# A new order of the loop turn in a fused attention and MLP kernel, with the feature banks divided between ScalarE and VectorE

**Profiler page.** How to read it: one execution, slowest core, us unless ns; L and a number is a source line. 1 busy time by engine, 2 the same in 40 slices (tenths; PEclk the granted TensorE clock), 3 DMA queues, 4 the chain that set the end, 5 groups by cost and what they waited for, 6 DMA issues and landing times.

```text
span 1576.4 us, 33173 instructions
## 1 busy us (share of the span) xinstructions
PE 1456.9 (92%) x12928; PEld 895.3 (57%) x12928; DVE 945.8 (60%) x2124; ACT 671.4 (43%) x1156; POOL 301.1 (19%) x542
## 2 busy tenths in 40 slices
PE   5699999999999999999999999999999999999987
PEld 3464746557474564746557474564746556474554
DVE  3674656747466583656747466584666747466563
ACT  2526163361724526164361724527154361724521
POOL 4311030401304031040401304021040401304010
PEclk8699999999999999999999999999999999999999
DMA  3000000000000000000000000000000000000000
GB/s 115 1 2 14 3 27 2 16 13 15 14 2 28 1 15 14 2 27 2 15 15 15 14 2 28 1 15 14 2 27 2 15 15 15 14 2 14 1 15 14
DMA packets 21943, 22.54 MB, mean 14 GB/s; under 512 B 3112, under 2 KB 21416, under 8 KB 21800
## 3 DMA queue, kind: packets, MB, share of 16 engines
q1 hardware_dynamic: 21536, 20.26, 4.0%
q10 hardware_dynamic: 264, 0.00, 0.0%
HBM read 11.86 MB, written 8.39 MB: 13 GB/s over the span
## 4 chain that ended last, share of the span: by engine, by line
issue 73%; POOL 16%; PE 6%; ACT 1%; DVE 1%; POOLq 1%; DMA 0%; SPq 0%; DVEq 0%
POOL xn L363 3%; PE fring L880 3%; POOL xres L374 2%; POOL rn_t L356 2%; POOL rn L360 2%; POOL y L385 2%; POOL rn_t L358 2%; POOL rn_t L354 2%; POOL y L388 1%; PE ring L838 1%; POOLq L115 1%; ACT feat L475 1%; PE fring L892 1%; ACT feat L483 1%; POOL w L395 0%
## 5 line engine op out<-in xcount | busy, mean ns | idle before, releaser
L880 PE MATMUL fring<-h,w 128*128 128x512 f16 x2048 | 482.8, 388 | 1.4
L880 PEld LDWEIGHTS fring<-h,w 128*128 128x128 f16 x2048 | 196.3, 99 | 275.8 <-issue 40.3
L592 DVE SCALAR_TENSOR_TENSOR h<-fring,h 128x512 f16<-128x512 f32 x192 | 130.0, 689 | 294.9 <-ACT h L420 293.7
L636 DVE TENSOR_TENSOR probs<-ring,causal 128x512 f32<-128x512 f32 x256 | 161.5, 677 | 130.8 <-PE ring L931 130.8
L385 POOL TENSOR_TENSOR y<-y,mv 128x512 f32<-128x512 f32 x30 | 31.9, 1062 | 1062.7 <-DVE rs L535 1062.7
L420 ACT ACTIVATE h<-fring 128x512 f16<-128x512 f32 x192 | 117.6, 613 | 203.4 <-PE fring L880 184.5
L838 PE MATMUL ring<-wqkv_sb,xT 128*128 128x512 f32 (+1 forms) x512 | 175.3, 492 | 26.2 <-issue 24.2
L931 PE MATMUL ring<-feat 64*128 64x128 f32 x2048 | 167.2, 295 | 30.7 <-DVE feat L743 19.7
L475 ACT ACTIVATE feat<-ring,cst 128x512 f32<-128x512 f32 x256 | 179.2, 799 | 8.0 <-PE ring L916 8.0
L931 PEld LDWEIGHTS ring<-feat 64*128 64x128 f32 x2048 | 132.8, 191 | 62.7 <-issue 36.7
L483 ACT ACTIVATE feat<-feat,cst 128x512 f32<-128x512 f32 x256 | 165.7, 756 | 0.0
(11 more groups left out here) (114 smaller groups left out, 1751.3 us busy)
## 6 DMA issues: line engine op xcount, KB each, us to landing
x_land<-in_x SPq DMA_DIRECT2D x16, 512.0 KB, 4.8
out<-y SPq DMA_DIRECT2D x16, 512.0 KB, 2.9
h<-in_k SPq DMA_DIRECT2D x1, 1024.0 KB, 8.0
wqkv_sb<-in_Wqkv SPq DMA_DIRECT2D x1, 768.0 KB, 6.3
h<-in_k SPq DMA_DIRECT2D x1, 512.0 KB, 5.4
bqkv_sb<-in_bqkv SPq DMA_DIRECT2D x1, 384.0 KB, 6.9
om<-in_omega SPq DMA_DIRECT2D x16, 4.0 KB, 3.5
wout_sb<-in_Wout SPq DMA_DIRECT2D x1, 256.0 KB, 2.7
```

The source lines that it names most:

```text
L592: stt(dst, bank, 0.0 if relu else X_SCALE, hi, ALU.max if relu else ALU.mult, ALU.subtract).then_inc(taken, 1)
L636: tt(probs[:, 2 * half + odd, :, :], ring[n % RING][:, :].rearrange("p (h t) -> p h t", h=4), causal[:, :].unsqueeze(1).to_broadcast([P, 4 ...
L880: ins = mm(fring[n % F_RING][:, :], w1[:, k, m * P:(m + 1) * P], h0[:, k, part, :], start=(k + part == 0), stop=(k == HT - 1 and part == 1))
```

**Starting point.**

| | before |
|---|---|
| median of three runs | 1579.79 us (1578.1 to 1580.46) |
| the profiled execution: its time | 1578.13 us |
| its span | 1576.4 us |
| PE busy | 1456.9 us (92%) |
| DVE busy | 945.8 us (60%) |
| ACT busy | 671.4 us (43%) |
| POOL busy | 301.1 us (19%) |
| mean granted TensorE clock | 0.972 of full speed |

**Computes.**

```python
def features(x):                       # x: B, H, T, 16
    xn = x / maximum(norm(x), 1e-12)
    proj = einsum('bhtd,rhdm->rbhtm', xn, omega)
    arg = clip(proj * sqrt(2 s) - s, -20.0, 20.0)
    return exp(arg) / sqrt(M) * sqrt(quad_weights)      # R * M = 64 features
q, k, v = split(x @ Wqkv + bqkv)
qf, kf = features(q), features(k)
# in chunks of 128 tokens, with the running sums kv and ksum
ctx = qf . cumsum(kf v);  den = maximum(qf . cumsum(kf), 1e-6)
x = layernorm(x + (ctx / den) @ Wout + bout)
h = relu(s0 * concat(x, -x) @ sign(k0)) * 2
h = relu(s1 * h @ sign(k1)) * 2
out = layernorm(x + s2 * h @ sign(k2))
```

**Patch.**

1. The feature banks are divided. ScalarE still takes banks 0 and 1 of each group of four as before (scaled Relu from PSUM, then Exp, then VectorE's clamp). For banks 2 and 3 VectorE does the scale and the addition from PSUM and a clip in place, and ScalarE the Exp; these need no clamp behind it.
2. The second layer's tiles run whole and earlier: tile 6 stands ahead of the first scores and tile 7 behind them, where tiles 6 and 7 were cut in halves between the chunks. VectorE's and ScalarE's halves of the MLP's work move with them.
3. The third layer (`mlp_out`) is spread, one token tile in each chunk, where all four stood behind the last chunk.
4. The output projection of the last chunk leaves the ring: it is done at the start of the next turn, into `s_ps` (`project_last`), behind `project_in(0)`. The two layer norms' scales are therefore computed there too, between `qkv(0)` and `qkv(1)` on VectorE, instead of at the end of the turn.
5. In the first part of the turn VectorE writes the first squares' sums and guess behind the low part of the turned layer norm, and the second ones behind four of the eight first-layer tiles. TensorE turns the layer norm's output ahead of only the last part (v) of `project_in(3)`.
6. GpSimd computes the next unit vectors before it finishes the second layer norm, and `keep` comes last. `sq` has four slots instead of two.

```diff
@@ -77,15 +77,24 @@
 def use_proj(c):
-    return (46, 53, 54, 55)[c]
+    return (46, 53, 54)[c]
 GROUPS = ((0, 0), (0, 1), (1, 0), (1, 1))
-USES = 56
-TURNS = USES // RING
+BY_ACT, BY_DVE = (0, 1), (2, 3)
+USES = 55
+def turns(bank):
+    return (USES - bank + RING - 1) // RING
 F_RING = 2
...
             mlp_weights()
-            with pool.Fori(0, B - 1) as i:
-                unit_vectors(i + 1, (i + 1) * P_STEPS)
-                keep(i + 1)
+            unit_vectors(1, P_STEPS)
+            keep(1)
+            with pool.Fori(0, B - 2) as i:
+                unit_vectors(i + 2, (i + 2) * P_STEPS)
                 finish(i)
+                keep(i + 2)
+            finish(B - 2)
...
             def sequence(f, a, following):
                 if a is not None:
-                    square(0, a)
-                    square(1, a)
+                    for t in range(3):
+                        square(t, a)
                 if f is not None:
                     for k in range(KT):
                         f_full(act, F_XT + k, f)
                         act.activation(xlnT[:, k, 0, :], fring[F_XT + k][:, :], ACT.Copy, scale=X_SCALE
                                        ).then_inc(f_high, 1)
                 if a is not None:
-                    square(2, a)
-                if f is not None:
-                    hidden_first(range(2), f)
-                if a is not None:
                     square(3, a)
                 if f is not None:
-                    hidden_first(range(2, HT), f)
+                    hidden_first(range(HT), f)
                     hidden(0, f)
                 if a is not None:
                     for g in range(4):
@@ -465,26 +475,30 @@
                                        ).then_inc(ring_drained[n % RING], 1)
                 if f is None:
                     act.wait_ge(om_ready, 1)
-                else:
-                    hidden(1, f)
                 for g, (half, w) in enumerate(GROUPS):
                     if a is not None:
-                        for j in range(4):
+                        for j in BY_ACT:
                             n = use_feat(g, j)
                             filled(act, n, a)
                             act.activation(feat[:, 4 * half + j, w, :], ring[n % RING][:, :], ACT.Relu,
                                            bias=col(TOP), scale=col(NEG_SQRT2S)
                                            ).then_inc(ring_drained[n % RING], 1)
-                    if f is not None and g:
+                    if f is not None:
                         hidden(1 + g, f)
                     if a is not None:
-                        for j in range(4):
+                        for j in BY_ACT:
                             taken(use_feat(g, j), a)
                             act.activation(feat[:, 4 * half + j, w, :], feat[:, 4 * half + j, w, :], ACT.Exp,
                                            bias=col(BIAS_K if w else BIAS_Q), scale=-1.0
                                            ).then_inc(feat_exp, 1)
-                if f is not None:
-                    hidden(5, f)
+                        for at, j in enumerate(BY_DVE):
+                            act.wait_ge(feat_clipped, a * 8 + 2 * g + at + 1)
+                            act.activation(feat[:, 4 * half + j, w, :], feat[:, 4 * half + j, w, :], ACT.Exp,
+                                           bias=col(ZERO if w else LN_Q), scale=-1.0
+                                           ).then_inc(feat_exp, 1)
+                if f is not None:
+                    for m in range(5, HT):
+                        hidden(m, f)
                 for c in range(TT):
                     if a is not None and c < TT - 1:
...
                 steps.mark(nc.vector.bn_stats(stats[:, 1, c, :], xres[:, c, :]))
+            def residual_last(f, steps):
+                dve.wait_ge(last_filled, f + 1)
+                tt(xres[:, TT - 1, :], s_ps[:, 0:EMBED], xres[:, TT - 1, :], ALU.add).then_inc(last_drained, 1)
+                dve.wait_ge(last_drained, f + 1)
+                steps.mark(nc.vector.bn_stats(stats[:, 1, TT - 1, :], xres[:, TT - 1, :]))
...
-            def sequence(f, a, more, base, total):
+            def sequence(f, a, base, total):
                 steps = Steps(dve, v_step, base, total)
-                beside = f is not None and a is not None and more
                 if a is not None:
                     qkv(0, a)
-                if f is not None and a is not None:
+                if f is not None:
+                    residual_last(f, steps)
+                    layernorm_scales(slice(0, 2), steps).then_inc(ln_scaled, 1)
+                if a is not None:
+                    qkv(1, a)
+                if f is not None:
                     dve.wait_ge(ln_scaled, f + 1)
                     for t in range(TT):
                         layernorm_out(t)
                 if a is not None:
-                    qkv(1, a)
+                    qkv(2, a)
+                if f is not None:
+                    for k in range(KT):
+                        low(k, f, fring[F_XT + k][:, :], xlnT[:, k, 0, :], xlnT[:, k, 1, :], f_drained[F_XT + k],
+                            False)
+                if a is not None:
                     norms(0, a)
                     norms(1, a)
                     guess_norms(0, range(0, 2), a, steps)
-                if f is not None:
-                    for k in range(KT):
-                        low(k, f, fring[F_XT + k][:, :], xlnT[:, k, 0, :], xlnT[:, k, 1, :], f_drained[F_XT + k],
-                            False)
-                if a is not None:
-                    qkv(2, a)
                     qkv(3, a)
+                if f is not None:
+                    hidden_first(range(4), f)
+                if a is not None:
                     norms(2, a)
-                if f is not None:
-                    hidden_first(range(2), f)
-                if a is not None:
                     norms(3, a)
                     guess_norms(1, range(2, 4), a, steps)
                 if f is not None:
-                    hidden_first(range(2, HT), f)
-                if f is not None:
+                    hidden_first(range(4, HT), f)
                     hidden(0, f)
-                    hidden(1, f)
                 for g, (half, w) in enumerate(GROUPS):
                     if a is not None:
-                        for j in range(4):
-                            dve.wait_ge(feat_exp, a * 2 * PAIRS + 4 * g + j + 1)
+                        for j in BY_DVE:
+                            n = use_feat(g, j)
+                            filled(dve, n, a)
+                            ts(feat[:, 4 * half + j, w, :], ring[n % RING][:, :], col(NEG_SQRT2S), col(NODE),
+                               ALU.mult, ALU.add).then_inc(ring_drained[n % RING], 1)
+                        for j in BY_DVE:
+                            n = use_feat(g, j)
+                            dve.wait_ge(ring_drained[n % RING], a * turns(n % RING) + n // RING + 1)
+                            ts(feat[:, 4 * half + j, w, :], feat[:, 4 * half + j, w, :], ARG_MAX, -ARG_MAX,
+                               ALU.min, ALU.max).then_inc(feat_clipped, 1)
+                    if f is not None:
+                        hidden(1 + g, f)
+                    if a is not None:
+                        for at, j in enumerate(BY_ACT):
+                            dve.wait_ge(feat_exp, a * 2 * PAIRS + 4 * g + at + 1)
                             ts(feat[:, 4 * half + j, w, :], feat[:, 4 * half + j, w, :],
                                float(np.exp(-ARG_MAX)) if w else col(LO_Q),
                                float(np.exp(ARG_MAX)) if w else col(HI_Q), ALU.max, ALU.min
                                ).then_inc(feat_ready, 1)
                     if f is None and g == 3:
                         mlp_gains()
-                    if f is not None:
-                        hidden(2 + g, f)
+                if f is not None:
+                    hidden(5, f)
+                    hidden(6, f)
                 if a is not None:
                     for half in range(2):
                         mask(0, half, a)
+                if f is not None:
+                    hidden(7, f)
+                    dve.wait_ge(stored, f * 16 + 16)
                 for c in range(TT):
                     if a is not None:
                         if c < TT - 1:
                             mask(c + 1, 0, a)
+                            take_sums(c, a, steps)
+                            divide(c, a, steps)
+                            mask(c + 1, 1, a)
+                            if c:
+                                residual(c - 1, a, steps)
+                    if f is not None:
+                        residual2(c, f, steps)
+                    if a is not None and c == TT - 1:
+                        residual(c - 1, a, steps)
                         take_sums(c, a, steps)
```

(138 more changed lines are left out.)

22 lines of the change are left out of this document (9 added, 13 removed).

**Outcome.** Change in run time: +2.9%.

The changed kernel takes 1626.19 us (median of 4 runs, 1620.54 to 1627.21), the kernel before 1579.65 us beside it: a ratio of 1.0289, 95% interval 1.0263 to 1.0314. It is slower by 46 us, outside the range of the prediction.

What follows compares the result with a forecast made beforehand. The prediction took TensorE, busy for 92% of the span, to bound the kernel. Over 15 turns it summed to -9 us with the clock up, +16 us with it falling, +8 us with the fall in two of three: 1588 us, range 1560 to 1606.

Steps and rivals of the forecast that it cites:

- The gain in the feature stage: Feature stage: the slow last projection, waiting scores and the clock's fall behind them should go, 4.7 us a turn less.
- The idle in the first part: From the boundary to the turned unit vectors: GpSimd's later chain leaves TensorE 4.1 us more idle a turn.
- the sum: First part of the turn: durations added in the new order, GpSimd beginning 17.2 us after the boundary's last matmul.
- The fall of the clock behind it: Behind the first part's idle: the clock falls in two turns of three, costing 1.7 us more where it does.
- The step that failed: the boundary: Between two turns: the old idle pieces of 0.96 and 0.48 us were kept, with no added cost for the turn's end.
- Head and tail: Once only: the head gains some 5 us in its ScalarE-bound features, and the tail loses as much.

**Why the prediction was wrong.**

**The main cause.** The kernel is 46 us slower because the new order of the turn costs more than the division of the banks gives. The division alone, put on the kernel before, took 1500.8 us against 1578.6, a gain of 5%. The spans (1576.4 before, 1500.0 with the division alone, 1625.1 after) say that all the rest of the change costs 125 us. Undone step by step it falls into three: 70 us for the first part of the turn, where the first guess of the norms stands behind the layer norm's low part, so that GpSimd's unit vectors come late and TensorE idles 5.3 us a turn instead of 1.4 (with this part in the old order the changed kernel took 1553.5 us); 28 us for the end of the turn, where 32 very short matmuls stand last before the loop's back branch (with this undone too it took 1528.4 us; undone alone it was worth 33 us, 1593.6 against 1626.2); and 26 us that are left. In the kernel with both orders back TensorE waits 27.8 us for the layer norm's scales, which now are computed inside the turn; that this is the 26 us was not tested. In the changed kernel itself this wait stands only in the tail (8.7 us), as a part of the projection runs ahead of it, so the 70 us are net of what that hid.

**The gain in the feature stage: right.** The prediction expected 4.7 us a turn, from a slow projection, scores that wait, and the fall of the clock behind them. With the division alone a turn went from 94.5 to 89.7 us, 4.7 us. It credited this to the division and to an MLP tile moved ahead of the scores. Beside the division the tile added nothing: from the tile behind the unit vectors to the boundary a turn took 63.81 us before, 58.94 with the division alone, and 58.13 after, where an output projection of 0.87 us had moved out of this stretch. With the moved tile but all banks on ScalarE it took 61.72 us (the kernel 1688.2 us), and the tile itself waited 1.97 us for a bank. TensorE's group of a projection and a tile, which the prediction put at 4.8 us, is 4.63 (704.29 to 708.92 us in the kernel before), so ScalarE's 4.6 was only just under it.

**The idle in the first part: right in size.** It expected 4.1 us a turn more. The idle pieces grew from 1.44 to 5.32 us, 3.9 us more. GpSimd began its chain 20.05 us after the last matmul before the boundary (698.68 less 678.63), where the sum had 17.2; the 2.9 us between them are what the boundary itself cost more in this turn (4.9 against 2.0 us, the next point but one).

**The fall of the clock behind it: right in size, held too unlikely.** The prediction gave it two turns in three, at 1.7 us, 1.1 us a turn. The MLP tile behind the unit vectors took 3.8 to 5.1 us in 14 of the 15 turns, where 3.62 is its time at full clock; in the turn at 714.20 us the granted clock at its start was 0.50. Its mean in the loop is 4.53 us, and the stretch from the turned layer norm to the turned unit vectors, which the fall also reaches, took 21.07 us on average in the loop and 20.25 in the last turn: 1.7 us a turn together. Both the idle and the branch have a part in it. With the first part in the old order the tile took 3.62 us in every turn, though the gap at the branch was still 2.8 to 3.4 us; where TensorE's loop was unrolled by two, it took 3.62 us in all seven turns inside the loop that no branch opened, with the same idle pieces. Yet the first turn, which no branch opens either, took 4.85 us, so the branch is not needed for it. At the branch itself the first projection took over 4 us behind ten of the 13 gaps of 2.9 to 3.5 us and 2.82 us behind the other three; with the end of the turn reordered it took 2.82 us behind all 13 gaps of 1.3 to 2.0 us. The Trainium skill, TensorE: Matmul & The Clock Gate, says in its Part 1 that a default half clock of 1.2 GHz is released by activity and comes back with idling. The runs agree: the granted clock was 0.67 behind the gap of 3.24 us and 1.00 again from 687.10 us on.

**The step that failed: the boundary.** The sum counted from the last matmul before the boundary with the old gap between two turns, and gave the new end of the turn no term. At the profiled turn the first gap grew from 1.35 to 3.24 us and the projections behind it lost 1.66 us instead of 0.63, as the clock fell to 0.67: 4.9 us instead of 2.0. Over all branches a boundary costs 4.4 us instead of 2.2, that is 2.2 us more at each of 13 branches, some 28 us of the 38 that separate the measured 1626 us from the forecast of 1588; the further fall of the clock behind the unit vectors is most of the rest. Nothing of this is a wait for another engine. At the unrolled last turn the same instructions followed without a gap; with TensorE's loop unrolled by two (1584.1 us) it went at every second boundary; and with 8 transposes of 0.12 us and 4 matmuls of 0.25 us last, instead of 32 of 0.03 us, it shrank to 1.58 us. The trace shows what goes with the gap: at each back branch a packet of 16 KB of instructions starts, and the first matmul follows 2.6 to 3.0 us behind its start. In the kernel before this packet starts 1.4 to 1.5 us before the last matmuls end, in the changed kernel 0.2 to 0.9 us after. At the boundaries that lost their branch there is no such packet. So TensorE's sequencer reaches the branch while the last matmuls are still queued, and those which last longer hide more of a fixed cost; how deep that queue is, no run here settles. The Trainium skill, Runtime: NRT & Kernel Launch, under Instruction fetch mechanics, says that a taken branch to a target outside the fetched window forces a fetch before work can go on. By that, a gap at each back branch and none in straight code are to be expected, and the trace agrees (3.24 us with the packet, and neither gap nor packet at the unrolled turn).

**Head and tail.** The head gained 6.0 us (5 forecast). The tail, in which one more turn lies, was forecast to lose 5 us beside what that turn gains and loses (4.7 less 4.1), 4.4 us in all, and it lost 5.7. With the division alone it was 4.9 us shorter, so the rest of the change cost it 10.6 us; 3.5 of these are the later unit vectors of its turn (30.6 us from the boundary instead of 27.1), which leaves some 7 us against the 5. The last layer norm waited 8.7 us for scales and output. Its four scaled copies on VectorE took 4.5 us, up to 1.23 us each where 0.41 is usual, while GpSimd worked on the second layer norm of the sequence before.

**What to carry to other kernels.**

Price the end of a hardware loop's turn by what stands last on the engine that bounds it: here longer instructions in the queue hid half of the back branch's 2.6 to 3.0 us, very short ones left it bare, and unrolled copies of the turn in the same trace show the boundary without it. Before a producer chain on a slow engine (here 13.8 us on GpSimd) is started later, check what covers its end; a few microseconds of idle there also cost clock behind them, here 1.7 us a turn. And time the parts of a compound change one by one: here one part was worth 5% and the others hid it.

**What the runs showed that was not expected.**

The back branch of TensorE's loop leaves 2.9 to 3.5 us of idle in the changed kernel, and with the clock's fall at both places it costs about 6.0 us: 42 us less by the medians with 7 of the 13 branches gone. The kernel before pays it too, 2.2 us a branch by its own trace, in a gap of 1.1 to 1.6 us and slower projections behind it.

In the kernel before, VectorE's layer norm outputs ran beside GpSimd's finishing of the second layer norm; the change moved GpSimd's work away from all but the last. One line's durations in ns (least, median, most), kernel before:

```profile
L686 DVE TENSOR_SCALAR xln<-xres,mv,rs x64: 397/1120/1198, 104.4 to 1519.5; 128x256 f32<-128x256 f32 x64
```

and the same operation in the kernel after:

```profile
L708 DVE TENSOR_SCALAR xln<-xres,mv,rs x64: 402/406/1231, 101.8 to 1567.0; 128x256 f32<-128x256 f32 x64
```

The operation takes 0.41 us alone and 1.12 us beside GpSimd. In the kernel before 42 of the 64 took longer, 0.68 to 1.20 us, and each of these overlaps GpSimd's work; in the kernel after the four of the tail do. GpSimd's own operations there last 1.06 us. The Trainium skill, SBUF — State Buffer, under Who interferes with whom, states that VectorE in a two-port mode and GpSimd take turns on a shared pair of ports, each for a whole instruction; the durations agree with that, though no view here shows in which mode VectorE's operation ran.
